# Spacing the projection jobs of a pair of heads over 60 of its 64 score steps in place of 54

**Profile.** One profiled execution on the slowest core, in us unless ns is written; L12 is line 12 of the kernel. 1 busy time (PEld: TensorE's weight loads), 2 busy tenths in 40 slices (PEclk: granted clock), 3 DMA queues, 4 the chain that ended last, 5 costly groups with the idle time before them and its releaser, 6 DMA issues.

```text
span 2363.5 us, 33406 instructions; the slowest of 8 cores (2346.6 to 2363.5 us)
## 1 busy us (share of the span) xinstructions
PE 2074.4 (88%) x10119; PEld 851.0 (36%) x10320; DVE 1171.5 (50%) x1791; ACT 1121.1 (47%) x1316; POOL 673.1 (28%) x558
## 2 busy tenths in 40 slices
PE   5899898889879878777899999997777789999998
PEld 2322222222223333333344444443333334444443
DVE  4555665566656867776422221115677642222355
ACT  1288788889777436667321111224666631111100
POOL 2232333333343466221020002217432011000343
PEclk9899999999999989998999999999999999999999
DMA  8200002310012241224483213424022447221343
GB/s 208 48 1 10 10 1 45 54 19 1 19 45 72 99 155 34 99 90 125 110 127 58 36 28 90 143 89 117 16 84 91 133 112 129 44 37 27 116 161 125
DMA packets 51641, 177.68 MB, mean 75 GB/s; under 512 B 6672, under 2 KB 7056, under 8 KB 49040
## 3 DMA queue, kind: packets, MB, share of 16 engines
q1 hardware_dynamic: 36352, 124.15, 15.3%
q0 software_dynamic: 15120, 51.39, 13.6%
HBM read 184.95 MB, written 41.95 MB: 96 GB/s over the span
## 4 chain that ended last, share of the span: by engine, by line
PE 67%; DVE 13%; issue 9%; ACT 5%; DMA 3%; POOL 1%; DVEq 1%; ACTq 0%; SPq 0%; POOLq 0%
PE PS L1218 23%; PE PS L1233 13%; PE PS L1095 7%; PE PS L1037 5%; PE PS L1140 4%; PE PS L1179 3%; PE PS L1130 2%; PE PS L1175 2%; DMA ARENA<-x 2%; ACT ARENA L1502 1%; PE PS L1151 1%; DVE ARENA L1287 1%; PE PS L1107 1%; DMA spill_x<-ARENA 1%; DVE ARENA L1407 1%
## 5 line engine op out<-in xcount | busy, mean ns | idle before, releaser
L1502 ACT ACTIVATE ARENA<-PS,gbias 128x1024 bf16<-128x1024 f32 x512 | 551.6, 1115 | 111.1 <-PE PS L1038 108.2
L1218 PE MATMUL PS<-ARENA 128*128 128x512 bf16 x2634 | 587.4, 383 | 3.1 <-issue 0.2
L1218 PEld LDWEIGHTS PS<-ARENA 128*128 128x128 bf16 x2688 | 264.9, 99 | 321.4 <-issue 11.7
L1326 DVE SCALAR_TENSOR_TENSOR ARENA<-PS,b_s,ARENA 128x512 bf16<-128x512 f32 x168 | 125.9, 750 | 434.0 <-ACT ARENA L1575 433.9
L1575 ACT ACTIVATE ARENA<-PS,b_s 128x512 f32<-128x512 f32 x168 | 115.3, 687 | 439.8 <-PE PS L1218 439.7
L1095 PE MATMUL PS<-ARENA 128*128 128x512 bf16 x1000 | 306.5, 392 | 15.3 <-ACT ARENA L1502 11.7
L1233 PE MATMUL PS<-ARENA 128*128 128x512 bf16 x1379 | 302.7, 379 | 5.9 <-DVE ARENA L1320 4.4
L1037 PE MATMUL PS<-ARENA 64*128 64x512 bf16 x512 | 202.2, 396 | 29.0 <-ACT ARENA L1502 25.8
L1038 PE MATMUL PS<-ARENA 64*128 64x512 bf16 x512 | 203.3, 398 | 0.0
L1233 PEld LDWEIGHTS PS<-ARENA 128*128 128x128 bf16 x1408 | 137.0, 98 | 167.7 <-issue 5.3
L931 POOL DMA_DIRECT2D ARENA<-l_w x36 | 19.0, 528 | 595.6 <-PE PS L1218 594.7
(11 more groups left out here) (125 smaller groups left out, 2614.3 us busy)
## 6 DMA issues: line engine op xcount, KB each, us to landing
ARENA<-spill_x SPq DMA_DIRECT2D x80, 512.0 KB, 4.1
spill_x<-ARENA SPq DMA_DIRECT2D x64, 512.0 KB, 2.7
ARENA<-l_w POOLq DMA_DIRECT2D x44, 512.0 KB, 6.2
ARENA<-x SPq DMA_DIRECT2D x32, 512.0 KB, 5.1
ARENA<-l_w POOLq DMA_DIRECT2D x44, 256.0 KB, 9.4
ARENA<-xpos SPq DMA_DIRECT2D x8, 1024.0 KB, 7.5
ARENA<-spill_x SPq DMA_DIRECT2D x32, 256.0 KB, 2.8
out<-ARENA SPq DMA_DIRECT2D x16, 512.0 KB, 2.7
```

What stands on the lines that cost most here:

```text
L1218: k = e.matmul(bank(2 * p + ag), m.W1[cc % 4][:, c * 256 + ag * 128:c * 256 + ag * 128 + 128], m.XW[b][:, c, :], start=c == 0, stop=c == 7)
L1326: e.scalar_tensor_tensor(m.H2[b][cc], bank(2 * mlp_pair(i)[0]), b1c[:, cc:cc + 1], m.GL[i % 3], ALU.add, ALU.mult).then_inc(s.V_h2, 1)
L1502: e.activation(exps(u), bank(2 * (u % 2), 2), AF.Exp, bias=gbias[a % 2][:, b:b + 1], scale=GSCALE).then_inc(s.S_exp, 1)
```

**Timings so far.**

| what | value |
|---|---|
| time, median of 3 runs | 2363.77 us |
| the profiled execution's own time | 2365.01 us |
| its span on the slowest core | 2363.5 us |
| granted TensorE clock of that core, mean | 0.962 |
| TensorE (PE) busy | 2074.4 us, 88% |
| ScalarE (ACT) busy | 1121.1 us, 47% |
| VectorE (DVE) busy | 1171.5 us, 50% |
| GpSimd (POOL) busy | 673.1 us, 28% |
| 110 to 185 us, inside the first pair: PE busy, ACT busy | 68.17 and 59.67 of 75 us |
| first and last start of an exponential of the global attention | 107.7 and 800.5 us |

**Reference program.**

```python
B, T, D = x.shape                       # T = 2048, D = 1024 on each core
q = _split_heads(x @ wq_w + wq_b)       # 16 heads of 64
k = _split_heads(x @ wk_w + wk_b)
v = _split_heads(x @ wv_w + wv_b)
q, k = _rope(q, k)
logits = jnp.einsum('bhqd,bhkd->bhqk', q, k) * HEAD_DIM ** (-0.5)
attn = jax.nn.softmax(logits, axis=-1)
y = jnp.einsum('bhqk,bhkd->bhqd', attn, v)
...
x = _layernorm(x + y @ wo_w + wo_b)
x = _layernorm(x + _L0_ffn_ref(x, ...))  # two layers of local attention and gated MLP
```

**Modification.** In the loop over the first six pairs the number of steps over which the jobs are spread goes from 54 to 60. Nothing else is changed: the jobs, their order, the cap of 3 job matmuls in a step and the work of a step stay as they were. The seventh pair (42 of its 48 steps) and the eighth are not touched.

```diff
             for kind, c in PAIR_JOBS:
                 self.push(kind, 0, p + 1, c)
-            self.pairs([(p, j) for j in range(4)], 54, 3)
+            self.pairs([(p, j) for j in range(4)], 60, 3)
```

**Forecast.** TensorE was taken as the limit in steps with jobs, ScalarE in the job-free end. Filling six idle steps a pair, 6 x 0.18 = 1.1 us, gains 6.5 us over six pairs, giving 2358 us, range 2349 to 2367 us.

**Effect.** Run time went down by 1.2%.

| | before (54) | after (60) |
|---|---|---|
| time, median | 2364.64 us | 2339.85 us |
| ratio, 95% interval | | 0.9884 (0.9844 to 0.9924) |
| profiled execution | 2365.01 us | 2340.30 us |
| span, slowest core | 2363.5 us | 2338.8 us |
| TensorE busy | 2074.4 us, 88% | 2094.3 us, 90% |

What follows compares the result with a forecast made beforehand.

Steps and rivals of the forecast that it cites:

- TensorE sets the pace, and a job matmul costs about 0.22 us: Inside pairs with jobs: a step takes TensorE 0.86 us plus about 0.22 us per job matmul, above ScalarE's 1.04 us on average.
- the idle time in the free steps at the end: Job-free end of a pair: TensorE idles 0.18 us a step; filling six of ten gains 1.1 us a pair, 6.5 us in all.
- the end of the pair would move as a whole: Pair's end: last Q projection, square and sum all move together by six steps, keeping their distance in steps.
- TensorE's wait ahead of scores: TensorE's waits for ScalarE before scores, 13.6 us over all pairs: half would go, agreeing in size with the gain.
- the jobs as evenly spread: Steps with jobs: an average of 1.33 or 1.93 matmuls a step over 54 steps, 1.2 or 1.73 over 60.
- the wait for GpSimd's last square stays: Last sums of squares in a pair: their wait for GpSimd's square, about 2.2 us a pair, stays.
- The feared loss at the turn of the pair: Six pair turns: later rotary embedding, square, maximum and bias make TensorE or ScalarE wait 3 us more each, giving 2375 us.

**Why the prediction was wrong.**

**The outcome and its main cause.** Spreading the jobs over 60 steps in place of 54 took 24 us off 2364 us. The jobs, the next pair's projections and sums of squares, moved against work that is tied to the ends of chunks (each pair has four chunks of 16 steps) and did not move, and thereby two kinds of collision went away. In the three pairs without V projections (10.0 us of the gain) it is the end of the pair: with 54 steps GpSimd's multiplies of the third chunk ran just when VectorE took the last maxima to the bias of the next pair's exponentials, and two operations on four columns took 1.30 and 1.04 us in place of 0.23 and 0.16. With the spacing left at 54 and only these multiplies held until the bias was there, such a pair went from 81.8 us (mean) to 78.8; with the reciprocals of that chunk moved late as well, to 78.1; with 60 steps it takes 78.3 to 78.7. In the three pairs with V projections (14.1 us) the end is worth only about 0.9 us, as those two runs show (87.0 to 86.0 us in the second pair). There it is mainly the turns, the places where VectorE copies one chunk's accumulators out before the next chunk's values can start: in the second pair two turns and one projection that waited for VectorE lost 4.0 us before and lose 0.1 us after.

**Right: TensorE sets the pace, and a job matmul costs about 0.22 us.** After the change a step with one job matmul takes 1.07 us and one without 0.86, as before, and no work was added or removed.

**Wrong in size: the idle time in the free steps at the end, put at 0.18 us for each of six steps, 6.5 us in all.** Ten steps were taken as free before and four after. In the plan the last job stands at step 56 of 0 to 63 in a pair with V projections and at step 54 in the others, so seven and nine are free, and it moves to steps 60 and 59: by four and five steps, 27 in six pairs in place of 36. Nor does each lose 0.18 us. TensorE may run ahead of ScalarE's exponentials by the two pairs of PSUM banks that hold the scores, so the free steps do not all run at ScalarE's pace: in the second pair before, steps 54 and 55 lost 0.00 and 0.03 us, step 56 held the last sums, and of the steps well behind it the last four lost 0.15, 0.15, 0.14 and 0.25. A run with 50 steps, which has two or four free steps more in a pair than 54, should by this term have been slower, and was faster, ratio 0.9956 (0.9941 to 0.9971). Nor is a free end dear in itself: with 54 steps and multiplies and reciprocals late, all nine end steps still free, the pairs without V projections were as short as with 60.

**The step that failed: the end of the pair would move as a whole, so that its waits stay.** The prediction said that the last Q projection, its square, the sums and the bias move together and keep their distances. They do, by four or five steps; what it left out is the work that stays, the copy of the accumulators, four reciprocals (0.85 us each) and two multiplies of the third chunk, which falls into steps 49 to 58. It took TensorE's wait ahead of scores, 13.6 us on the slowest core, for idle time of the free steps. On core 1, where this wait is 10.4 us before and 2.9 after, its longest case, 3.85 us in the fifth pair, was ScalarE standing 3.13 us at the bias, and the trace before named VectorE's operation as what ended that. The loss behind the last sums fell from 6.25 to 1.48 us in the fifth pair. Of the 6.25 us, some 2 us came after the wait itself: the granted TensorE clock fell to 0.50, 1.2 of 2.4 GHz, and three steps took 1.51 us each:

```profile
517.60:521.50 3.90, 0.09 (x1) 0.00 (x0) 1.97 (x5) 1.67 (x4) 2.29 (x3) 0.74 0.01 1
521.50:526.00 4.50, 4.47 (x12) 0.74 (x12) 0.00 (x0) 3.75 (x4) 0.00 (x0) 0.50 0.70 116
526.00:529.00 3.00, 2.83 (x13) 0.68 (x13) 0.00 (x0) 2.73 (x4) 0.00 (x0) 0.95 0.00 0
```

These are stretches of the end of the fifth pair before: length, busy time of PE, its weight loads, DVE, ACT and POOL, then the granted clock, the share of the DMA engines and GB/s. The Trainium skill, "TensorE: Matmul & The Clock Gate", Part 1, describes a clock gate with these two levels which falls to the lower when TensorE idles; the trace agrees: TensorE worked 0.09 us of the 3.9 us stretch in which the clock fell (0.74 is the mean of that stretch). The fall is not gone with the change: behind the last sums of that pair after, two steps still take 1.51 us, most of the 1.48 us that are left.

**Overlooked: the plan's job-free steps in the middle of a pair, 4 us of a pair with V projections.** The prediction took the jobs as evenly spread. A job may not enter the bank of a projection just finished, so from step 31 of such a pair on the plan with 54 places bursts, three steps with three matmuls and then two with none. At a turn the new chunk's values wait until VectorE has copied the accumulators out (1.2 us); a burst covers that, and empty steps lay it bare. With 54 the turns at steps 34 and 50 of the second pair were bare and lost 1.09 and 1.57 us, and a projection lost 1.36 us behind reciprocals; with 60 bursts stand at both turns and the three lose 0.1 us together. With 61 the empty steps were back at both turns, 1.57 us each, and the pair took 85.1 us against 82.5: one step more of spacing, 2.6 us lost. With 54 and the bursts held two steps, the same three losses fell from 4.0 to 0.3 us; the pair gained only 1.6 us, since its last sums then lost 5.1 us in place of 2.3.

**Right in kind, and paid: the wait for GpSimd's last square stays.** It was put at 2.2 us a pair unchanged; it grew, 13.4 to 15.4 us in all on core 1, and only in the three pairs without V projections (2.33 to 2.96 us each), in which four reciprocals now stand ahead of the last rope. The feared loss at the turn of the pair, 3 us each, did not come: ScalarE had no gap before the bias.

**What stays open.** The turns were tried by uncovering both (61 steps) and by covering them (bursts held), not by a run that covers them and leaves the end untouched. The first pair's gain of 5.2 us was read from its steps only: the two turns and the projection lose 1.01, 1.57 and 1.71 us before and 0.06, 0.03 and 0 after. That the pairs without V projections are some 1 us shorter still with 61 steps than with 60 is explained in part only: TensorE's wait for the last square is 2.48 us there in place of 2.96.

**What to carry to other kernels.**

A spacing that moves jobs past fixed work is no smooth knob: here 50, 54, 60 and 61 steps gave 2351, 2364, 2340 and 2342 us. Before forecasting, list for each step what the plan really places in it (empty steps and bursts, not the average), and lay beside it the work tied to the ends of chunks on every engine; then look in the trace at which operation ended the longest waits. Where a tiny operation takes five or six times what it takes elsewhere in the trace, find what another engine was doing in it.

**What was not expected of the hardware.**

Two small operations of VectorE were held by GpSimd's multiplies: a tensor_scalar on 128x4 took 1.30 us and a tensor_tensor on 128x4 1.04 us, each ending within 0.03 us of a multiply of GpSimd, and 0.23 and 0.16 us once the multiplies were held back. The Trainium skill, "SBUF — State Buffer", section "Who interferes with whom", says that VectorE and GpSimd share a pair of ports as an exclusive lock, taken by a tensor_scalar in a two-port mode and by an operation with two SBUF inputs against a GpSimd operation that reads SBUF, and that the later one waits until the other ends. The traces agree in the length: the two operations lasted until 0.03 and 0.02 us after the multiply's end, so the delay is what was left of the multiply. In the first case VectorE's record starts 0.01 us ahead of the multiply's, so which of the two came first can't be read from it, and no run here shows the mode of the tensor_scalar.
